# Decayed attention scores with queries on the partitions, merged with the probabilities before the transposes

### Which function is being tuned?

```python
qs = softmax(q); ks_ = softmax(k); gs = log_sigmoid(k) / 16
# gla_scan: S = S * exp(g_t)[..., None] + k_t[..., None] * v_t[..., None, :]
#           o_t = einsum('bhk,bhkv->bhv', q_t, S)
o_lin = gla_scan(qs, ks_, v, gs)
y = sliding_window_attn(rope(q), rope(k), v)      # blocks of 64, window 64
o_ = (0.5 * y + 0.5 * o_lin).astype(bfloat16).astype(float32)
o = o_.transpose(0, 2, 1, 3).reshape(b, n, H * D) @ Wo
```

### Which lines change?

The causal scores get the queries on the partitions, in the layout of pr, instead of the keys. The mask becomes an additive one (0 or -3e38), which TensorE puts into X1 with the identity; for the first 64 rows of the tile only the 64 keys of that half are computed. VectorE's merge clips the sums at 0, which turns the masked ones into 0, and adds them to pr in place, in two instructions. After that TensorE transposes pr into X1, and ScalarE copies X1 into pa. In TensorE's turn the causal scores move to the place of the transposes, and the transposes move behind inter_and_update. VectorE merges before add_out instead of after it. The zero-padded key copy ktF is gone. The constant cum gets an SBUF tile of its own, the epilogue's last turns are put in the same order, and the semaphore counts follow.

```diff
--- before.py
+++ after.py
@@ -223,7 +223,6 @@
         ked = SM[:, 0:P]
         su = SM[:, 0:P]
         stage = f_s[:].rearrange("p a n -> p (a n)")
-        cum = stage[:, 3840:3970]
         w_raw = [raw_qkv[:]] + [stage[:, 1536 + 768 * j:2304 + 768 * j] for j in range(NC - 1)]
         o_raw = [raw_o[:], pa[:, 0, :], pa[:, 1, :], qtT[:, 0].rearrange("p b h n -> p (b h n)")]
 
...
@@ -682,10 +681,15 @@
                                                 accum_out=psm[:, r, j:j + 1])
                 last.then_inc(s["p_exp"], 1)
 
+            def copy_pa(t):
+                wait_tile(act, s["pt_done"], t)
+                wait_tile(act, s["o_done"], t, 2)
+                if number(t) == 0:
+                    act.wait_ge(s["wo_lo"], NC)
+                nc.scalar.activation(pa[:, t.p % 2, :], X1[:], ACT.Copy).then_inc(s["pa_ev"], 1)
+
             def copy_ktT(t):
                 wait_tile(act, s["ktT_done"], t)
-                wait_tile(act, s["at_done"], t, 1)
-                nc.scalar.activation(ktF[:, 0:WIN], SM[:, 0:WIN], ACT.Copy)
                 nc.scalar.activation(ktT[:, t.p % 2, :], SM[:, 0:P], ACT.Copy).then_inc(s["ktT_ev"], 1)
 
             def split_high(i, job, part):
...
@@ -784,6 +788,8 @@
                 if n == 0:
                     for job in range(NC):
                         split_high(0, job, 3)
+                if l2.real():
+                    copy_pa(l2)
                 if x_tile_at(n):
                     x_high(x_tile_at(n), PW)
                 if item_at(n):
...
@@ -972,10 +979,13 @@
             def merge(t):
 
                 wait_tile(dve, s["at_done"], t)
-                wait_tile(dve, s["o_done"], t, 2)
-                if number(t) == 0:
-                    dve.wait_ge(s["wo_lo"], NC)
-                nc.vector.tensor_tensor(pa[:, t.p % 2, :], X1[:], cau[:], ALU.mult).then_inc(s["pa_ev"], 1)
+                wait_tile(dve, s["pn_p"], t)
+                v = pr[:, t.p % 2, :]
+                half = lambda a: a.rearrange("p (h n) -> p h n", h=GRP)[:, 0:2, 0:WIN]
+                nc.vector.scalar_tensor_tensor(out=half(v), in0=half(X1[:]), scalar=0.0, in1=half(v),
+                                               op0=ALU.max, op1=ALU.add)
+                nc.vector.scalar_tensor_tensor(out=v[:, 2 * P:], in0=X1[:, 2 * P:], scalar=0.0, in1=v[:, 2 * P:],
+                                               op0=ALU.max, op1=ALU.add).then_inc(s["pm_d"], 1)
 
             def state(t):
 
...
@@ -1128,10 +1138,10 @@
                     nf4_low(t.i - 1)
                 if l1.real():
                     gla_k(l1)
+                if l2.real():
+                    merge(l2)
                 if l3.real():
                     add_out(l3)
-                if l2.real():
-                    merge(l2)
                 if l2.real():
                     state(l2)
                 if l1.real():
...
@@ -1312,11 +1322,18 @@
                 r = t.p % 2
                 wait_tile(pe, s["qt_d"], t)
                 wait_tile(pe, s["ktT_ev"], t)
-                for b, keys in enumerate((ktF[:], ktT[:, r, :])):
-
-                    last = nc.tensor.matmul(X1[:, b * 256:(b + 1) * 256], keys,
-                                            qtT[:, r, b].rearrange("p h n -> p (h n)"),
-                                            start=False, stop=(b == 1), skip_group_check=True)
+                wait_tile(pe, s["pa_ev"], t, 1)
+                half = lambda a: a.rearrange("p (h n) -> p h n", h=GRP)[:, 0:2, 0:WIN]
+                nc.tensor.matmul(half(X1[:]), identb[:], half(cau[:]), start=True, stop=False)
+                nc.tensor.matmul(X1[:, 2 * P:], identb[:], cau[:, 2 * P:], start=False, stop=False)
+                for b in range(2):
+
+                    keys = (b + 1) * WIN
+                    for hp in range(2):
+                        j = 2 * b + hp
+                        last = nc.tensor.matmul(X1[:, j * P:j * P + keys],
+                                                qtT[:, r, b, 2 * hp:2 * hp + 2, :].rearrange("p h n -> p (h n)"),
+                                                ktT[:, r, 0:keys], start=False, stop=(j == 3))
                 last.then_inc(s["at_done"], 1)
 
             def project_out(t):
...
@@ -1378,11 +1395,9 @@
 
             def probabilities(t):
                 r = t.p % 2
-                wait_tile(pe, s["pn_p"], t)
-                wait_tile(pe, s["pa_ev"], t, 1)
+                wait_tile(pe, s["pm_d"], t)
                 for j in range(GRP):
-                    last = nc.tensor.matmul(X1[:, j * P:(j + 1) * P], pr[:, r, j * P:(j + 1) * P], ident[:],
-                                            start=(j == 0), stop=False, is_transpose=True, skip_group_check=True)
+                    last = nc.tensor.transpose(X1[:, j * P:(j + 1) * P], pr[:, r, j * P:(j + 1) * P], ident[:])
                 last.then_inc(s["pt_done"], 1)
 
             def inter_and_update(t):
...
@@ -1432,12 +1447,12 @@
                 if l3.real():
                     project_out(l3)
                 if l2.real():
-                    probabilities(l2)
+                    gla_scores(l2)
                 if l1.real():
                     turn_q(l1)
                 if l2.real():
-                    gla_scores(l2)
                     inter_and_update(l2)
+                    probabilities(l2)
                 if l1.real():
                     scores(l1)
                 if x_tile_at(n):
...
@@ -1565,11 +1580,10 @@
             win[:, ver, b, :, :] = np.where(ok, 0.0, MASKED)[:, None, :]
     win = np.ascontiguousarray(win.reshape(P, 2, 512))
 
-    key = np.arange(P)[:, None]
-    query = np.arange(WIN)[None, :]
-    cau = np.zeros((P, 2, GRP, WIN), np.float32)
-    cau[:, 0] = ((key >= WIN) | (query >= key))[:, None, :]
-    cau[:, 1] = (query + WIN >= key)[:, None, :]
+    n = np.arange(P)[:, None] % WIN
+    cau = np.zeros((P, 2, 2, P), np.float32)
+    for b in range(2):
+        cau[:, b] = np.where(n + b * WIN >= slot, 0.0, -3e38)[:, None, :]
     cau = np.ascontiguousarray(cau.reshape(P, 512))
 
     j = np.arange(P)[:, None]
```

More of the change, by code:

```diff
@@ L196, in layer @@
         cau = sb("cau", [P, 512], BF16)
+        cum = sb("cum", [P, 130])
         cumh = sb("cumh", [P, 130], F16)
@@ L203, in layer @@
         ktT = sb("ktT", [P, 2, P])
-        ktF = sb("ktF", [P, P])
         krT = sb("krT", [P, 4, WIN])
@@ L247, in layer @@
             kmx_d nkm_a kabs_ev kneg_d krope_d g_d gl_d rks_d kt_d qmx_d nqm_a qrope_d rq_d qt_d pmx_d
-            rp_d pa_ev su_d em_d sr_d acc_d qrope_p krope_p qn_p pn_p
+            rp_d pm_d pa_ev su_d em_d sr_d acc_d qrope_p krope_p qn_p pn_p
             wqk_sc wqk_hi wqk_lo wo_sc wo_hi wo_lo w0_hi raw_a raw_b consts z_id
@@ L424, in _ @@
             for dst, src in ((cos[:], cosc), (sin[:], sinc), (stage[:, 0:1024], winmask), (stage[:, 1024:1536], causal),
-                             (cum, cumsum), (keep[:], keepc)):
+                             (cum[:], cumsum), (keep[:], keepc)):
                 sp.dma_start(dst, src).then_inc(s["consts"], 16)
@@ L852, in _ @@
             silu(0, 0)
+            copy_pa(l1)
             high_hidden(0, 0)
@@ L887, in _ @@
             nc.vector.memset(f_col[:], 0.0).then_inc(s["z_id"], 1)
-            nc.vector.memset(ktF[:], 0.0).then_inc(s["z_id"], 1)
             cos_b = lambda t, n: cos[:, t.i % 2, t.p, :].unsqueeze(1).to_broadcast([P, n, P // 2])
@@ L1193, in _ @@
             nc.vector.tensor_copy(cau[:], stage[:, 1024:1536]).then_inc(s["z_id"], 1)
-            nc.vector.tensor_copy(cumh[:], cum).then_inc(s["z_id"], 1)
-            dve.wait_ge(s["z_id"], 8)
+            nc.vector.tensor_copy(cumh[:], cum[:]).then_inc(s["z_id"], 1)
+            dve.wait_ge(s["z_id"], 7)
             x_statistics(1)
@@ L1247, in _ @@
             gla_q(l1)
+            merge(l1)
             add_out(l2)
-            merge(l1)
             hidden(0, 0)
@@ L1460, in _ @@
             pe.wait_ge(s["consts"], 96)
-            pe.wait_ge(s["z_id"], 8)
+            pe.wait_ge(s["z_id"], 7)
             turns(pe, turn)
@@ L1515, in _ @@
             project_out(l2)
-            probabilities(l1)
             gla_scores(l1)
             inter_and_update(l1)
+            probabilities(l1)
             half_hidden(0, 1, "g", [])
```

### What does the profiler show before the change?

How to read it: one execution, slowest core, us unless ns; L and a number is a source line. 1 busy time by engine, 2 the same in 40 slices (tenths; PEclk the granted TensorE clock), 3 DMA queues, 4 the chain that set the end, 5 groups by cost and what they waited for, 6 DMA issues and landing times.

```text
span 1932.0 us, 41424 instructions
## 1 busy us (share of the span) xinstructions
PE 1834.2 (95%) x10798; PEld 1203.0 (62%) x10798; DVE 1519.5 (79%) x3853; ACT 1182.7 (61%) x4840; POOL 1267.3 (66%) x1164
## 2 busy tenths in 40 slices
PE   4899999999999999999999999999989999999997
PEld 3566666666666666666666666666656654444443
DVE  5999899999999999999999999999999966302122
ACT  5677676776776777767766677767666645412121
POOL 2767777777777777777777777777766647212121
PEclk8999999999999999999999999999999999999999
DMA  6111111111111111111111111111201024000000
GB/s 221 52 34 41 37 50 47 45 44 44 45 44 44 42 42 43 47 42 42 42 42 42 42 49 44 42 42 34 84 30 30 23 82 137 33 1 22 0 22 22
DMA packets 85450, 90.49 MB, mean 47 GB/s; under 512 B 14216, under 2 KB 56456, under 8 KB 85384
## 3 DMA queue, kind: packets, MB, share of 16 engines
q1 hardware_dynamic: 85384, 89.71, 15.0%
HBM read 76.48 MB, written 13.18 MB: 46 GB/s over the span
## 4 chain that ended last, share of the span: by engine, by line
PE 34%; DVE 25%; issue 24%; POOL 14%; ACT 1%; DVEq 1%; POOLq 0%; DMA 0%; ACTq 0%
PE bank L1346 6%; POOL f_acc L555 6%; DVE f_s L1045 5%; PE bank L1374 5%; PE bank L1474 4%; PE bank L1317 3%; PE bank L1392 3%; PE bank L1335 3%; POOL qc L521 2%; DVE f_nrm L1032 2%; DVE qc L896 2%; PE bank L1308 2%; DVE qtT L948 2%; POOL hl L601 2%; PE bank L1492 2%
## 5 line engine op out<-in xcount | busy, mean ns | idle before, releaser
L555 POOL TENSOR_TENSOR f_acc<-f_acc,f_s 128x512 f32<-128x512 f32 x429 | 549.3, 1280 | 32.6 <-POOL f_acc L555 0.4
L1346 PE MATMUL bank<-wh,xh 128*128 (+2 forms) x1024 | 335.3, 327 | 7.1 <-DVE cumh L1194 6.0
L1346 PE MATMUL bank<-wl,xh 128*128 (+2 forms) x1024 | 335.2, 327 | 0.0
L1346 PE MATMUL bank<-wh,xl 128*128 (+2 forms) x1024 | 334.9, 327 | 0.0
L1045 DVE TENSOR_SCALAR f_s<-f_nrm 128x512 f32<-128x512 f32 x480 | 291.8, 667 | 3.5
L539 POOL TENSOR_TENSOR pr<-pr,rp 128x512 f32<-128x512 f32 x128 | 133.0, 1039 | 228.7 <-DVE rp L970 228.7
L680 ACT ACTIVATE pr<-bank,pmx 128x128 f32<-128x128 f32 x512 | 180.9, 366 | 126.5 <-DVE pmx L963 126.5
L652 ACT ACTIVATE qe<-bank,nqm 128x128 f32<-128x128 f32 x512 | 180.9, 365 | 124.7 <-DVE qs L899 96.5
L1474 PE MATMUL bank<-xh,w 128*128 (+3 forms) x704 | 218.4, 379 | 1.4 <-ACT sg L826 1.4
L1204 DVE SCALAR_TENSOR_TENSOR hf<-bank,sg 128x512 f32<-128x512 f32 (+1 forms) x44 | 30.3, 689 | 220.1 <-PE bank L1474 205.3
L601 POOL TENSOR_TENSOR hl<-hf,hh 128x512 f16<-128x512 f32 (+1 forms) x44 | 51.6, 1174 | 231.3 <-ACT hh L832 231.3
(11 more groups left out here) (176 smaller groups left out, 4718.3 us busy)
## 6 DMA issues: line engine op xcount, KB each, us to landing
f_blk<-wa SPq DMA_DIRECT2D x33, 320.0 KB, 2.9
f_raw<-wb SPq DMA_DIRECT2D x33, 256.0 KB, 2.7
dequantised<-f_w SPq DMA_DIRECT2D x33, 256.0 KB, 2.0
w<-dequantised SPq DMA_DIRECT2D x33, 256.0 KB, 4.3
raw_qkv<-wq SPq DMA_DIRECT2D x29, 256.0 KB, 2.4
raw_o<-wo SPq DMA_DIRECT2D x29, 256.0 KB, 2.6
f_recb<-scales SPq DMA_DIRECT2D x99, 64.0 KB, 2.6
f_absb<-scales SPq DMA_DIRECT2D x99, 64.0 KB, 2.6
```

The source lines that it names most:

```text
L555: nc.gpsimd.tensor_tensor(f_acc[:], f_acc[:], f_s[:, step, :], ALU.add).then_inc(s["f_ad"], 1)
L1346: last = nc.tensor.matmul(dst, av, w[:, sl + c, lo:hi], start=(n == 0), stop=(n == 3 * NC - 1))
```

### How long did it take before?

| what | value |
|---|---|
| time, median of 3 | 1934.46 us (1933.87 to 1935.08) |
| the profiled execution's own time | 1933.87 us |
| its span in the trace | 1932.0 us |
| TensorE (PE) busy | 1834.2 us, 95% |
| VectorE (DVE) busy | 1519.5 us, 79% |
| GpSimd (POOL) busy | 1267.3 us, 66% |
| ScalarE (ACT) busy | 1182.7 us, 61% |
| chain that ended last | PE 34%, DVE 25%, issue 24%, POOL 14% |

### What was predicted before the run?

TensorE was taken to bound the turns, busy 291 of 300 us. About +0.9 us per four turns, 0.4 us of it absorbed, taken as +0.5 us over 32 groups, gave +16 us: 1950 us, range 1930 to 1972 us.

### Faster or slower?

The kernel now needs 0.55% more time.

The changed kernel took 1945.89 us (median of 5, 1943.95 to 1946.93) against 1934.81 us (1933.87 to 1936.65) for the kernel before, run on the same chip: 11.1 us more, a ratio of 1.0055 with a 95% interval of 1.0041 to 1.0070.

The account below looks back on a forecast made before the run.

Parts of the forecast that it names:

- The order costs 0.9 us in the kt turn: Turn waiting for kt: merge and transposes now precede the mask product, which starts near 904.2 instead of 903.33: 0.9 us lost.
- Filling the wait for qc gains 0.2 us: Turn waiting for qc: scores move into the 0.98 us wait, so the next scores start about 0.2 us earlier.
- 0 to 0.15 us more work for TensorE per turn: TensorE, every turn: 0.87 us of score matmuls replaced by bias and smaller score products of 0.8 to 1.05 us.
- 0.4 us of the kt turn's loss vanish in the wait for qc: Per four turns: 0.4 us of about +0.9 us vanishes in the later qc stall, which does not wait for TensorE alone.
- The 0.9 us never shows: Rival: TensorE runs later, kt is ready in time, qc filling gives 0.3 us per group: 1925 us; chance of faster 0.20.

### Why was the prediction right on the time, and where its steps missed?

The time was forecast as 1950 us, slower; measured were 1945.89 us against 1934.81 us. The loop holds four turns of TensorE, which differ: two plain ones, whose length TensorE's own work sets, one in which it waits for the decayed keys kt of VectorE (the kt turn), and one in which it waited for the rotated queries qc of GpSimd (the qc turn). **The main cause of the 11 us is the kt turn: it grew by 1.14 us, from 11.86 to 13.00 us, once in four turns.** Of that, 0.70 us is the merge and the transposes, which the change puts between kt and the next window scores (0.73 us from kt to their mask product before, 1.43 us after). The other 0.44 us is f_safe, a ten-column VectorE instruction of the weight quantisation that ends with a GpSimd add and takes 1.17 instead of 0.73 us. Against this stand 0.90 us less in the qc turn, where the causal scores fill the wait for qc, and 0.20 us more in each plain turn: 1.14 + 0.20 + 0.20 - 0.90 = 0.64 us per four turns, 15.4 us in the 24 passes of the loop, of which some 5 us came back outside it. The share of f_safe was tested: with it taken out of both kernels they took 1914.79 and 1920.60 us, a difference of 5.8 us instead of 11.1, and of 0.21 instead of 0.64 us per four turns. The 0.70 us is read from the two traces; with f_safe out of both kernels the kt turn was still 0.69 us longer (11.99 against 11.30 us), which agrees but does not separate it from the 0.20 us of added work. A run meant to take the wait for the merge away made the merge itself slow and decided nothing.

- *The order costs 0.9 us in the kt turn.* Right in mechanism. Forecast was a mask product 0.87 us later against kt; measured were 0.70 us. From the end of kt the transposes could start after 0.59 us and not 0.8 us (909.87 to 910.46), and they took 0.49 us.
- *Not foreseen: 0.44 us more for f_safe.* The prediction has no term for a change in VectorE's path up to kt. f_safe ends within 0.04 us of the end of a GpSimd add in the three traces looked at, and takes 0.23, 0.73 or 1.17 us as it starts 1.08, 0.56 or 0.13 us after the add. The Trainium skill, page "SBUF — State Buffer", section "SBUF: two separate sides", says that of a VectorE instruction with two SBUF inputs and a GpSimd instruction that reads SBUF the one that starts first holds off the other for its whole length. The traces agree with it, by these durations.
- *Filling the wait for qc gains 0.2 us.* This step was mis-sized: the turn became 0.90 us shorter (12.52 to 11.62 us) although it holds 0.20 us more work. What it takes beyond a plain turn fell from 1.22 us (12.52 - 11.30) to 0.12 us (11.62 - 11.50). The 0.2 us has no sum in the prediction, whose own rows have scores of 0.87 us and a wait of 0.98 us that can hold them. With nothing but the scores moved ahead of the transposes of qc, this turn of the kernel before became 0.84 us shorter and the kernel fell to 1902.34 us (ratio 0.9824). So the change carries a good reordering inside it, and gives it all back, and more, elsewhere.
- *0 to 0.15 us more work for TensorE per turn.* Measured were 0.20 us (11.30 to 11.50 us). The mask and scores take 1.07 us instead of 0.87 us. The upper half computes 64 keys only, but eight fp32 passes take 0.89 us whether four of them have 64 columns or all have 128. So the half that is left out saves nothing, and the 0.18 us of the mask products comes on top; with all 128 keys the plain turns took 11.55 us.
- *0.4 us of the kt turn's loss vanish in the wait for qc.* Less did: the qc turn took 11.68 us with the scores moved alone, and 11.62 us in the changed kernel, 0.06 us less, or 0.26 us if the 0.20 us of added work that it also hides is counted. The two turns do trade in a small way: without the mask products the two plain turns fell by 0.17 us each, the qc turn grew by 0.21 us and the time fell by only about 3 us (1943.33 us). TensorE is busy for 294 of 300 us in the changed kernel, yet 0.17 us less work per turn is worth little. As the traces read, VectorE delivers last in the other two turns: kt in one, and in the qc turn qtT, the decayed queries, at 942.46 us, right before the scores start at 942.51 us.
- *The 0.9 us never shows*, the way to the other side, did not happen: TensorE's wait for kt grew from 0.3 to 1.0 us a time.

That the total came near was luck in good part: the gain in the qc turn was forecast 0.7 us too small, while f_safe (0.44 us) was missing, the plain turns were put too low and 0.4 us was taken as absorbed where 0.06 to 0.26 us was.

### What carries over to other kernels?

In a loop whose turns differ, write down the length of each turn before and after, and not the average: here +1.14, +0.20, +0.20 and -0.90 us hide behind a difference of half a per cent (the turn that waits for kt, the two that TensorE sets, and the one that waited for qc). A product that depends on nothing new belongs in front of one that waits (33 us here, for moving the causal scores ahead of the transposes of qc), and a dependent pair such as merge and transposes does not belong behind the operand that comes last. Look at how long tiny VectorE instructions take: one of ten columns that took 1.17 us here ended with another engine's instruction, and took 0.23 us when it met that one near its end.

### What did the runs show of the hardware?

- A VectorE scalar_tensor_tensor of 128x256 took 1490 ns on average with both inputs in SBUF while GpSimd was adding in SBUF, and 415 ns with one input in PSUM; of 128x128, 759 and 288 ns. The run with both in SBUF also wrote bf16, which was not separated. It took 51 us more than the changed kernel; a wait of ScalarE for the merge, which it added, was not separated either.
- With both inputs in SBUF and GpSimd idle at its start, a VectorE scalar_tensor_tensor of 128x512 took 0.66 us; the GpSimd add of 128x128 that began 0.07 us after it took 0.89 us, and 0.45 us at another time.
- Eight fp32 passes with 128 weight columns took 0.89 us with half of them 64 columns wide and 0.89 us with all of them 128 columns wide.
